# The end of a sorted mixture of experts: answers in eight buffers on two queues, layer norm and transposes by groups in the same block

## What was changed

The answers get eight buffers instead of six (the two new ones lie over the experts' up weights), and the loads of the odd pieces go out on ScalarE's queue, the even ones on SyncE's. In the same block VectorE takes statistics of each piece and, for each group of four sequences, the variance and the factors; ScalarE takes the root, normalizes X and copies the transposes, which TensorE makes for each group, into XT. The separate blocks for the layer norm, the clearing and the transposes go. The next attention's weights are loaded at the start of its own block, where its engines wait for them, and the old semaphores are cleared on SyncE behind those loads. XT is now allotted outside, and the last stage's tile Y lies over a tile that is free by then.

```diff
--- before.py
+++ after.py
@@ -340,12 +341,17 @@
             if loads is not None:
                 @block.sync
                 def _(sp):
+                    for dst, src in own:
+                        sp.dma_start(dst, src).then_inc(own_in, 16)
+                    c.clear_retired(sp)
                     for dst, src in loads[0]:
                         sp.dma_start(dst, src).then_inc(loads[1], 16)
 
             @block.gpsimd
             def _(pool):
                 plink = Chain(pool, pchain)
+                if own is not None:
+                    pool.wait_ge(own_in, 16 * len(own))
 
                 def divide(n):
                     pool.wait_ge(sums, n + 1)
...
@@ -382,6 +388,9 @@
 
             @block.tensor
             def _(pe):
+                if own is not None:
+                    pe.wait_ge(own_in, 16 * len(own))
+
                 def project(piece):
 
                     g, kind, m = piece
...
@@ -1412,12 +1426,10 @@
 
 
 
-def latent_and_experts(c, X, A, K, a):
+def latent_and_experts(c, X, A, XT, K, a):
 
     nc = c.nc
     with ExitStack() as s:
-        c.stage = "la"
-        XT = c.sb(s, "XT", [P, DC, N])
         c.stage = "moe"
         w0 = {k: c.sb(s, k, shape) for k, shape in {"gate": [P, DC, E0], "prio": [T, E0], "thresh": [T, THRESH],
                                                     "upto": [T, E0, E0], "tile": [1, TILES], "lnw": [T, D]}.items()}
...
@@ -1444,7 +1456,6 @@
             tile_expert = c.sb(s2, "tile_expert", [1, TILES], I32)
             route_top4(c, "rt", A, X, XR, XT, K, w0, small, slot, share, tile_expert)
             sparse_experts(c, "moe", X, A, XT, XR, K, w, started, slot, share, w0["ids"], tile_expert, padded, a)
-    layernorm(c, "ff0l", X)
 
 
 def first_of(link, dve, work, best, rank, pick, prio, n):
...
@@ -1638,13 +1649,18 @@
         OB = c.psum(s, "OB", [P, 2, 512])
         TX, TH = c.psum(s, "TX", [P, 512]), c.psum(s, "TH", [P, 512])
         (gu_ready, silu_done, hid_ready, chunk_done, added, marked, x_turned, xT_sb, g_ready, t_silu, th_sb,
-         h_turned, hT_sb, o_ready, y_sb, summed, r_added) = (c.sem(n) for n in (
+         h_turned, hT_sb, o_ready, y_sb, summed) = (c.sem(n) for n in (
             "gu_ready", "silu_done", "hid_ready", "chunk_done", "added", "marked", "x_turned", "xT_sb", "g_ready",
-            "t_silu", "th_sb", "h_turned", "hT_sb", "o_ready", "y_sb", "summed", "r_added"))
+            "t_silu", "th_sb", "h_turned", "hT_sb", "o_ready", "y_sb", "summed"))
         placed = [c.sem(f"placed{i}") for i in range(2)]
         x_in = [c.sem(f"x_in{i}") for i in range(RING)]
         y_out = [c.sem(f"y_out{i}") for i in range(OUTR)]
+        st, mv = c.sb(s, "st", [T, B, 6]), c.sb(s, "mv", [T, B, 2])
+        sc, nb = c.sb(s, "sc", [T, B, 1]), c.sb(s, "nb", [T, B, 1])
+        (var_done, sd_done, ready, x_done, x_back, xt_new) = (
+            c.sem(n) for n in ("var_done", "sd_done", "ready", "x_done", "x_back", "xt_new"))
         flat = [t.rearrange("t b d -> t (b d)") for t in (XR[:, 0, :, :], XR[:, 1, :, :], A[:, :, :])]
+        flat.append(w["wgu"][0:T, 0, :, :].rearrange("t e n -> t (e n)"))
         SIZE = PB * TOPK * D
         answers = [t[:, i * SIZE:(i + 1) * SIZE] for t in flat for i in range(2)]
         NA = len(answers)
...
@@ -1653,6 +1669,19 @@
         SHARED = G * SCH
         def done_out(eng, i):
             eng.wait_ge(y_out[i % OUTR], 16 * (i // OUTR + 1))
+
+        def load_answers(eng, first):
+
+            for i in range(TILES - OUTR, TILES):
+                done_out(eng, i)
+            for n in range(first, PIECES, 2):
+                rows = n * PB * T * TOPK
+                eng.dma_start(answers[n].rearrange("t (b n) -> t b n", b=PB),
+                              a["m_out"][rows:rows + PB * T * TOPK, :].rearrange(
+                                  "(b t k) d -> t b (k d)", b=PB, k=TOPK)).then_inc(r_in[n], 16)
+
+        def seqs(g):
+            return slice(g * GB, (g + 1) * GB)
 
         with nc.Block() as block:
             @block.sync
...
@@ -1663,15 +1692,7 @@
                     if i >= RING:
                         done_out(sp, i - RING)
                     sp.dma_start(xr[:, i % RING, :], a["m_in"][i * P:(i + 1) * P, :]).then_inc(x_in[i % RING], 16)
-                for i in range(TILES - OUTR, TILES):
-                    done_out(sp, i)
-                for n in range(PIECES):
-                    if n >= NA:
-                        sp.wait_ge(r_added, n - NA + 1)
-                    rows = n * PB * T * TOPK
-                    sp.dma_start(answers[n % NA].rearrange("t (b n) -> t b n", b=PB),
-                                 a["m_out"][rows:rows + PB * T * TOPK, :].rearrange(
-                                     "(b t k) d -> t b (k d)", b=PB, k=TOPK)).then_inc(r_in[n % NA], 16)
+                load_answers(sp, 0)
 
             @block.gpsimd
             def _(pool):
...
@@ -1695,8 +1716,8 @@
                         in_=y[:, i % OUTR, :], in_offset=None, bounds_check=N * TOPK + SLOTS - 1,
                         oob_is_err=False).then_inc(y_out[i % OUTR], 16)
                 for n in range(PIECES):
-                    pool.wait_ge(r_in[n % NA], 16 * (n // NA + 1))
-                    r = answers[n % NA].rearrange("t (b k d) -> t b k d", b=PB, k=TOPK)
+                    pool.wait_ge(r_in[n], 16)
+                    r = answers[n].rearrange("t (b k d) -> t b k d", b=PB, k=TOPK)
                     pool.tensor_tensor(r[:, :, 2, :], r[:, :, 2, :], r[:, :, 3, :], ALU.add).then_inc(pair_done, 1)
 
             @block.tensor
...
@@ -1794,6 +1815,20 @@
                 turn_h(TILES - 1)
                 tile_down(TILES - 1, before)
 
+                def turn_back(g):
+                    pe.wait_ge(x_done, GB * (g + 1))
+                    pe.wait_ge(th_sb, TILES)
+                    if g >= 2:
+                        pe.wait_ge(xt_new, DC * (g - 1))
+                    for ch in range(DC):
+                        for j in range(GB):
+                            last = pe.transpose(HB[:, g % 2, ch, j * T:(j + 1) * T],
+                                                X[:, g * GB + j, ch * P:(ch + 1) * P], K["ident"][0:T, 0:T])
+                        last.then_inc(x_back, 1)
+
+                for g in range(G):
+                    turn_back(g)
+
             @block.scalar
             def _(act):
                 for n in range(SHARED):
...
@@ -1822,6 +1857,30 @@
                     gated(i)
                     if i + 2 < TILES:
                         take_x(i + 2)
+
+                def root(g):
+                    act.wait_ge(var_done, g + 1)
+                    act.activation(sc[:, seqs(g), :], sc[:, seqs(g), :], ACT.Sqrt).then_inc(sd_done, 1)
+
+                def normalize(g):
+                    act.wait_ge(ready, g + 1)
+                    for b in range(g * GB, (g + 1) * GB):
+                        act.activation(X[:, b, :], X[:, b, :], ACT.Identity, scale=sc[:, b, :],
+                                       bias=nb[:, b, :]).then_inc(x_done, 1)
+
+                def take_back(g):
+                    for ch in range(DC):
+                        act.wait_ge(x_back, g * DC + ch + 1)
+                        act.activation(XT[:, ch, g * GT:(g + 1) * GT], HB[:, g % 2, ch, 0:GT],
+                                       ACT.Copy).then_inc(xt_new, 1)
+
+                load_answers(act, 1)
+                for g in range(G):
+                    root(g)
+                    if g >= 1:
+                        take_back(g - 1)
+                    normalize(g)
+                take_back(G - 1)
 
             @block.vector
             def _(dve):
...
@@ -1874,14 +1933,35 @@
                 take_out(TILES - 1)
 
                 link = Chain(dve, summed)
+
+                def factors(g):
+                    dve.wait_ge(sd_done, g + 1)
+                    link(dve.reciprocal(sc[:, seqs(g), :], sc[:, seqs(g), :]))
+                    dve.scalar_tensor_tensor(out=nb[:, seqs(g), :], in0=mv[:, seqs(g), 0:1], scalar=-1.0,
+                                             in1=sc[:, seqs(g), :], op0=ALU.mult, op1=ALU.mult).then_inc(ready, 1)
+
                 for n in range(PIECES):
-                    dve.wait_ge(r_in[n % NA], 16 * (n // NA + 1))
-                    r = answers[n % NA].rearrange("t (b k d) -> t b k d", b=PB, k=TOPK)
+                    dve.wait_ge(r_in[n], 16)
+                    r = answers[n].rearrange("t (b k d) -> t b k d", b=PB, k=TOPK)
                     link(dve.tensor_tensor(r[:, :, 0, :], r[:, :, 0, :], r[:, :, 1, :], ALU.add))
                     xg = X[:, n * PB:(n + 1) * PB, :]
                     link(dve.tensor_tensor(xg, xg, r[:, :, 0, :], ALU.add))
                     dve.wait_ge(pair_done, n + 1)
-                    dve.tensor_tensor(xg, xg, r[:, :, 2, :], ALU.add).then_inc(r_added, 1)
+                    link(dve.tensor_tensor(xg, xg, r[:, :, 2, :], ALU.add))
```

(53 more changed lines are left out.)

## The program it belongs to

```python
# _L0_ffn_ref, the routed experts (16 experts, top 4, D = 256); B, T = 16, 100
act = jax.nn.silu(g) * u
down = jnp.einsum('tei,ehi->teh', act, w2)
routed = jnp.einsum('te,teh->th', wfull, down)
...
return hid + (routed + shared).reshape(b, s, h)
...
x = _layernorm(x + _L0_ffn_ref(x, ...), axis=-1)
x = _layernorm(x + _L1_attn_ref(x, L1_attn_Wq, L1_attn_Wk, L1_attn_Wv, L1_attn_Wo), axis=-1)
# _L1_attn_ref: Q, K, V = projections of x, rope on Q and K, causal softmax, times V, times Wo
```

## Baseline

| what | value |
|---|---|
| time, median of 3 runs | 2977.24 us (2975.57 to 2978.55) |
| the profiled execution's own time | 2974.83 us |
| its span | 2973.0 us |
| PE busy | 2546.7 us, 86% of the span |
| DVE busy | 1516.4 us, 51% |
| ACT busy | 1337.2 us, 45% |
| POOL busy | 719.2 us, 24% |
| answers' pieces, first issue | 1764.88 us from the span's start |
| first projection of the next attention | 1836.38 us |

### One profiled run, no edit

One profiled execution on the slowest core, in us unless ns is written; L12 is line 12 of the kernel. 1 busy time (PEld: TensorE's weight loads), 2 busy tenths in 40 slices (PEclk: granted clock), 3 DMA queues, 4 the chain that ended last, 5 costly groups with the idle time before them and its releaser, 6 DMA issues. The chain is left out here.

```text
span 2973.0 us, 71576 instructions
## 1 busy us (share of the span) xinstructions
PE 2546.7 (86%) x28853; PEld 1727.9 (58%) x28853; DVE 1516.4 (51%) x3017; ACT 1337.2 (45%) x2072; POOL 719.2 (24%) x832
## 2 busy tenths in 40 slices
PE   5937999999998999998576963888999999998495
PEld 3624666666665666665444742554666666665374
DVE  4765888888873222222522444763444444445402
ACT  3524777777764333333101211544555555555312
POOL 1324444545420100001163333441000000000502
PEclk9976999999999999999587986899999999999697
DMA  1017777777746000000422333001101101100241
GB/s 47 1 25 193 196 203 202 199 195 206 200 102 233 1 0 0 0 0 0 132 68 88 101 113 105 1 1 65 44 24 44 45 23 45 45 23 17 114 149 51
DMA packets 87431, 245.48 MB, mean 83 GB/s; under 512 B 17647, under 2 KB 33992, under 8 KB 82728
## 3 DMA queue, kind: packets, MB, share of 16 engines
q1 hardware_dynamic: 77539, 224.84, 26.1%
q0 software_dynamic: 9264, 17.78, 1.9%
q10 hardware_dynamic: 432, 0.04, 0.0%
HBM read 147.70 MB, written 30.26 MB: 60 GB/s over the span
## 5 line engine op out<-in xcount | busy, mean ns | idle before, releaser
L1355 DVE TENSOR_REDUCE xa_mx<-xa_SB 100x1 f32<-100x482 f32 (+1 forms) x768 | 487.4, 656 | 108.8 <-PE xa_SB L1169 72.7
L2118 ACT ACTIVATE xa_Pb<-xa_ST 128x800 f32<-128x800 f32 x384 | 300.6, 834 | 301.1 <-PE xa_ST L2022 301.1
L1306 ACT ACTIVATE xa_Pb<-xa_ST 128x600 f32<-128x600 f32 x512 | 335.8, 670 | 129.2 <-PE xa_ST L1201 94.5
L1169 PE MATMUL xa_SB<-xa_KS,xa_QS 96*100 96x482 bf16 (+1 forms) x768 | 299.9, 392 | 3.7 <-DMA xa_KS<-xa_kp 2.1
L2201 DVE TENSOR_TENSOR xa_V<-xa_PV,xa1k_bv 128x256 f32<-128x256 f32 x192 | 81.4, 424 | 331.1 <-PE xa_PV L2006 331.1
L1197 PE MATMUL xa_ST<-xa_QS,xa_KS 99*128 99x100 bf16 x3072 | 237.4, 210 | 1.8 <-ACT xa_QS L1298 0.7
L2211 DVE TENSOR_SCALAR xa_Pb<-xa_Pb,xa_hi 128x800 f32<-128x800 f32 x384 | 226.3, 629 | 12.4 <-ACT xa_Pb L2118 11.4
L1218 PE MATMUL xa_OB<-xa_Pb,xa_V 128*17 128x100 f32 x6144 | 207.5, 253 | 4.8 <-DMA xa_V<-in_ctxV 4.5
L2006 PE MATMUL xa_PV<-xa1k_wv,xa1k_cx 128*128 128x256 f32 x768 | 207.4, 392 | 4.2 <-DVE xa_V L2201 4.2
L1197 PEld LDWEIGHTS xa_ST<-xa_QS,xa_KS 99*128 99x128 bf16 x3072 | 176.6, 99 | 49.0 <-issue 18.7
L2022 PE MATMUL xa_ST<-xa_Qd,xa_kT 32*128 32x200 f32 x3072 | 184.4, 354 | 11.3 <-ACT xa_Pb L2118 9.7
(11 more groups left out here) (391 smaller groups left out, 4567.1 us busy)
## 6 DMA issues: line engine op xcount, KB each, us to landing
xa_KS<-xa_kp SPq DMA_DIRECT2D x384, 192.0 KB, 3.5
xa_V<-in_ctxV SPq DMA_DIRECT2D x64, 408.0 KB, 4.9
xa_kf<-in_ctxT SPq DMA_DIRECT2D x32, 768.0 KB, 5.6
xa1k_cx<-in_ctxT SPq DMA_DIRECT2D x16, 1536.0 KB, 6.6
ff_w<-in_L1f_w SPq DMA_DIRECT2D x16, 1024.0 KB, 7.7
m_in<-in_k_pad_rows SPq DMA_DIRECT2D x1, 8385.0 KB, 34.9
moe_xr<-m_in SPq DMA_DIRECT2D x65, 129.0 KB, 2.1
moew_wgu<-in_L0m_wgu SPq DMA_DIRECT2D x1, 5632.0 KB
```

What stands on the lines that cost most here:

```text
L1169: last = pe.matmul(SB[0:T, k % 2, 0:hi - lo], QS[0:STK, q, j, :], KS[0:STK, q, j, lo:hi], start=True, stop=(part < 2), skip_group_check=True)
L1306: act.activation(Pb[:, half, j, :].rearrange("k (c t) -> k c t", c=2), ST[0:KB, k % 2, :, 0:3 * T], ACT.Exp, scale=HD ** -0.5).then_inc(S[ ...
L1355: dve.tensor_reduce(mx3[:, q % 2, j, part:part + 1], SB[0:T, k % 2, 0:CUTS[part + 1] - CUTS[part]], AX_X, ALU.max).then_inc(S["maxed"], 1)
L2118: act.activation(Pb[:, n % 2, :, i, :], ST[:, :, 2 * T * i:2 * T * (i + 1)], ACT.Exp, scale=HD ** -0.5).then_inc(exp_done, 1)
```

## A guess before measuring

VectorE was to set the pace until 1808; plus 3 us tail, 4 us block end, 8 us weights and 2.5 us cold clock gives 1825.5 against 1836.4, 11 us saved: 2966 us, 8 in 10 between 2957.5 and 2972.5.

## Timing with the edit

Change in run time: -0.48%.

| | before | with the change |
|---|---|---|
| time, median | 2977.93 us (2975.57 to 2983.76, 7 runs) | 2960.52 us (2959.63 to 2970.3, 7 runs) |
| ratio to before | 1 | 0.9952 (95% interval 0.9937 to 0.9967) |
| profiled execution's own time, span | 2974.83, 2973.0 us | 2966.21, 2964.2 us |
| first issue of an answer's load | 1764.88 us | 1769.65 us |
| from it to VectorE's last addition to X | 37.95 us | 42.02 us |

The kernel became faster by 0.48% (0.33% to 0.63%), 14.3 us by the ratio; the two medians are 17.4 us apart. The two profiled executions differ by only 8.8 us in span, because the one with the change is 5.8 us late long before the change acts: the layer norm behind the first attention starts at 193.5 us in it and at 187.7 us before. The same start varied between 187.3 and 194.6 us in the kernels run for this study.

The account below looks back on a forecast made before the run.

Parts of the forecast that it names:

- serial string of layer norm, block ends, clearing and transposes: Between last expert tile and first rotary projection: separate layer norm with its boundary, clearing and transposes go; 11 us saved.
- VectorE was forecast to set the pace: While the eight answer pieces arrive: 8 x 3.8 + 4 x 0.9 = 34 us of VectorE work, ending near 1808.
- The transfers were said to set the pace before: Answer pieces before the change: they come every 3.9 us, while VectorE needs 3.08 us for one.
- The tail behind VectorE: After VectorE's end: the last group's normalizing, transposes and copies on ScalarE add an estimated 3 us, reaching 1811.
- The block's end: End of the answers' block, before the next attention: costs 0.6 to 5.7 us, taken as 4, reaching 1815.
- The weights: Start of the next attention: 1.4 MB taking about 8 us, newly exposed; the first projection waits for them until 1823.
- The cold clock: First projection: TensorE has stood idle and starts at half clock, costing an estimated 2.5 us.
- The way to the other side: Same stretch: queues slow each other, VectorE 5 us later, boundary 5.7 us, half-clock start 5 us; kernel about 2979 us.
- The sum before the cold clock: From the answers to the first projection: VectorE 1808, tail 1811, boundary 1815, weights 1823, without the half-clock start.

## Review

### Why the prediction was right, and where its terms were off

The forecast was 2966 us against 2977, a gain of 11 us in a range of 5 to 20 us; measured was a gain of 0.48% (0.33% to 0.63%), 14.3 us, with a median of 2960.52 us. Stretches below are counted from the first issue of a load that brings back the experts' answers: the first projection of the next attention came 71.5 us after it before the change and 56.1 us after it with the change, each in one profiled execution. Of these 15.4 us, 1.8 us are lost again behind the first projection (from it to the end 1136.6 us before, 1138.5 us with the change), which leaves 13.6 us, close to the 14.3 us.

**The main cause.** The layer norm and the transposes no longer stand behind the answers. With both put back into blocks of their own, and all else of the change kept, the stretch took 72.1 us instead of 56.1 us and the kernel 1.0003 of the time before (0.9988 to 1.0019), so the whole gain is gone. The prediction said this much: what goes is a serial string of layer norm, block ends, clearing and transposes, and what it costs on VectorE lies within the pieces.

**VectorE was forecast to set the pace and to end its work, factors included, near 1808 us, 43.1 us after the first issue.** Right: the first pair came 2.8 us later than the first piece before (0 to 3 us were forecast), VectorE was busy for 31.05 of the 32.5 us from there on, and its last factors ended 44.1 us after the first issue. That its work took 33.6 us against a forecast of 34 us is partly luck. The eight pieces took 28.4 us instead of 30.4 us, as the forecast took for every piece an addition of 1.63 us, which VectorE needs only while GpSimd adds; without GpSimd it is 0.69 us. Aggregation and factors took 5.2 us instead of 3.6 us.

**The transfers were said to set the pace before, and nothing was expected of the second queue.** Right. With buffers and queues alone the kernel took 0.9989 of the time (0.9973 to 1.0005) and the stretch 72.2 us. In the stretch the second queue was worth less than nothing: with one queue and eight buffers it was 53.2 instead of 56.1 us, since pieces in order let VectorE start 3.6 us sooner. In the whole kernel's time this is not clear of noise (0.9937, 0.9916 to 0.9957, against 0.9952, 0.9937 to 0.9967).

**The tail behind VectorE, an estimated 3 us for the last normalizing, transposes and copies.** Too small, and the prediction names no row for it. From VectorE's last factors to the last copy of the transposes it took 48.6 - 44.1 = 4.5 us: four normalizing instructions 2.1 us, transposes at the lower clock (0.50 granted) with two copies 2.1 us, and the steps between them.

**The block's end, forecast at 0.6 to 5.7 us, with 4 in the sum.** This is the step that missed: it took 0.27 us, below the range. The prediction took the 5.7 us between the last addition and the layer norm for a price of the boundary, without saying who asks it. It is GpSimd's: in the block in which it issued 129 indirect transfers it needs 7.0 us at the end, counted from the last thing it does there. With only a wait added to keep GpSimd to the end of that block, the end took 7.1 us and the stretch 62.3 us. As the change lets GpSimd finish 11 us ahead of the block's end, the cost is hidden; that is 5.4 us of the gain, 5.71 us less 0.27 us, and it lies within what the folding brings. In the attention blocks, which have no indirect transfers, the same wait left the end at 0.5 us. In the kernel before, it was also what hid a later VectorE: buffers and queues alone made the last addition 3 us later and the next block only 0.8 us. That the indirect transfers are the reason was not tested by itself.

**The weights, 8 us of waiting that transposes hid before.** Right: 7.2 us from first issue to the first projection, in which no engine computes.

**The cold clock, an estimated 2.5 us.** The direction was right, and the size within the scatter. In the profiled execution of the change the first eight projection matmuls took 4.45 us instead of 2.92 us, 1.5 us more. In four other kernels, with all eight in the trace, that reach them the same way, after the wait for the weights, they took 4.84, 5.02, 5.70 and 5.70 us, 1.9 to 2.8 us more. The granted clock was 0.50 over the first 2.3 us of the projections with the change, against 1.00 before, where TensorE had been busy with transposes for 5.05 of the 6.3 us ahead of them.

**The way to the other side.** The prediction named one: queues that slow each other by 5 us, a block's end of 5.7 us and 5 us of cold clock. Of this only the first came true in part, about 3 us against one queue.

The sum before the cold clock was 58.1 us for the stretch (1823 less 1764.9) against a measured 56.1 us. It came out close partly by luck: the block's end was 3.7 us too large and the weights 0.8 us, while VectorE's end was 1.0 us too small and the tail 1.5 us. The clearing of semaphores, 5.7 us between two blocks before (from 1821.11, the end of the layer norm, to the first weight load), runs behind the weight loads on SyncE with the change (1822.40 to 1827.72).

```profile
...
1826.86 0.37 SPq L246 DMA_DIRECT2D sa_wq<-in_L1a_wq  x1
...
```

With the weights newly exposed this exchange is worth nothing by itself, as the kernel with buffers and queues alone and the one with all but the folding have the same stretch, 72.2 and 72.1 us.

### What to carry to other kernels

Where a loop of arriving pieces ends in a pass over everything (a norm, transposes), fold the pass into the pieces as long as the engine that takes it stays near the pieces' own pace; here that was worth 16 us of 72 us. Check then whether two engines that now work at the same time slow each other, as VectorE's additions (0.69 us) did beside GpSimd's (1.63 us). When a block's end is longer than others, look at which engine finished last and how long ago: here GpSimd owed 7 us at the end of the block with its indirect transfers, and it is best let go early. A second queue brought the last of these pieces about when one queue did (34.5 us after the first issue, against 35.7 and 34.9 us) and took away the order that lets the consumer begin.

### What the hardware showed that I had not expected

- The block with 129 indirect transfers of GpSimd ended 6.98, 6.98 and 6.99 us after GpSimd's last addition in three kernels, and 7.11 us after a wait added behind that addition; in the attention blocks, with no indirect transfer and a like wait, it was about 0.5 us.
- An addition over 100x512 floats took VectorE 0.69 us alone and 1.63 us while GpSimd added too.
- Loading 800 KB pieces of 4 KB rows as 100 or as 96 + 4 partitions gave the same 206 and 208 GB/s, at DMA shares of 0.64 and 1.04 of sixteen engines, while other loads of the same kernel moved 385 GB/s at 0.96.
- The first attention's end, long before the change, came between 187.3 and 194.6 us in different executions of the same code. A difference of a few microseconds in one profiled execution says little unless it is read from a common event.
